# Copying two accumulator banks on two engines: the second values bank moves from VectorE to ScalarE

### What does this kernel compute?

```python
xn = _layernorm(x, axis=-1)                 # x: (4, 4096, 1024)
q = split_heads(xn @ Wq) + pos[None, None]  # 16 heads of 64
k = split_heads(xn @ Wk) + pos[None, None]
v = split_heads(xn @ Wv)
scores = jnp.einsum('bhqd,bhkd->bhqk', q, k) * DIM_K ** (-0.5)
scores = jnp.where(causal_mask[None, None], m_inf, scores)
attn = jax.nn.softmax(scores, axis=-1)
s = jnp.einsum('bhqk,bhkd->bhqd', attn, v).transpose(0, 2, 1, 3).reshape(B, S, E) @ Wo
gate, up = xn @ wg.T, xn @ wu.T             # hidden 3072, dequantised weights
g = _silu((_silu(gate) * up) @ wd.T)
out = x + s * g
```

### What does the change do?

At the end of a block VectorE copies `av[0]` alone, and ScalarE copies `av[1]`, in a new function `empty_second`, which stands in ScalarE's order behind the exponential two steps after the block's last step. There it waits for the last values matmul and until the block before has been scaled. The semaphore `av_read1` counts its copies; whoever waited for two counts of `av_read` waits for one of each.

```diff
@@ tensor, values(k)
-                            tensor.wait_ge(av_read, 2 * block_of(k))
+                            tensor.wait_ge(av_read, block_of(k))
+                            tensor.wait_ge(av_read1, block_of(k))
@@ scalar
                 def log_sum(blk, hd):
                     if hd == 0:
-                        scalar.wait_ge(av_read, 2 * (blk + 1))
+                        scalar.wait_ge(av_read, blk + 1)
...
                     else:
+                        scalar.wait_ge(av_read1, blk + 1)
                         scalar.activation(rs[64:128, :], avs[1][0:64, :], AF.Ln).then_inc(ln_done, 1)
+
+                def empty_second(k):
+                    blk = block_of(k)
+                    scalar.wait_ge(av_done, k + 1)
+                    if blk >= 1:
+                        scalar.wait_ge(ao_done, blk)
+                    scalar.copy(avs[1][:], av[1][:]).then_inc(av_read1, 1)
@@ scalar, for k in range(NSTEP), behind the exponential of step k
+                    if k >= 2 and is_last(k - 2):
+                        empty_second(k - 2)
...
+                empty_second(NSTEP - 1)
                 log_sum(NP * NJ - 1, 0)
@@ vector
-                    for hd in range(2):
-                        vector.tensor_copy(avs[hd][:], av[hd][:]).then_inc(av_read, 1)
+                    vector.tensor_copy(avs[0][:], av[0][:]).then_inc(av_read, 1)
 
                 def block_scaled(blk):
                     p, j = blk // NJ, blk % NJ
                     vector.wait_ge(rs_done, blk + 1)
-                    vector.wait_ge(av_read, 2 * (blk + 1))
+                    vector.wait_ge(av_read, blk + 1)
+                    vector.wait_ge(av_read1, blk + 1)
```

More of the change, by code:

```diff
@@ L325, in build_program @@
                                               sem("av_done"))
+        av_read1 = sem("av_read1")
         av_read, ln_done, rs_done, ao_done = (sem("av_read"), sem("ln_done"), sem("rs_done"),
```

### What does the profiler show before the change?

The page is one execution under the profiler, slowest core; times in us unless marked ns, Lnnn a source line. Parts: engine busy times, 40 slices in busy tenths (PEclk is TensorE's granted clock), DMA queues, the critical chain, the costliest instruction groups (busy, mean ns, idle before and its releaser), DMA issues.

```text
span 1412.8 us, 22402 instructions; the slowest of 8 cores (1406.5 to 1412.8 us)
## 1 busy us (share of the span) xinstructions
PE 1318.8 (93%) x7272; PEld 597.4 (42%) x7272; DVE 603.5 (43%) x1339; ACT 743.3 (53%) x802; POOL 43.8 (3%) x66
## 2 busy tenths in 40 slices
PE   3899999999999999899999999999999998987997
PEld 1444444444444444544444444444444444332333
DVE  5736455464311112544353443443533534333545
ACT  1322221221111110067888888787888887888772
POOL 1000000010000002000000000000000000000000
PEclk9999999999999999999999999999999999999999
DMA  9433242424334442000000100000000000007885
GB/s 252 109 51 83 53 99 36 99 42 64 49 83 93 80 92 52 16 16 1 16 1 1 31 1 1 16 1 16 1 1 16 1 1 16 1 8 181 228 206 155
DMA packets 31245, 80.22 MB, mean 57 GB/s; under 512 B 3744, under 2 KB 3872, under 8 KB 31008
## 3 DMA queue, kind: packets, MB, share of 16 engines
q1 hardware_dynamic: 23184, 50.37, 12.6%
q0 software_dynamic: 7520, 28.31, 12.4%
q10 hardware_dynamic: 432, 0.10, 0.0%
HBM read 90.31 MB, written 16.78 MB: 76 GB/s over the span
## 4 chain that ended last, share of the span: by engine, by line
PE 82%; ACT 7%; issue 5%; DVE 4%; DMA 2%; DVEq 0%; ACTq 0%; POOL 0%; SPq 0%; POOLq 0%
PE sc L454 16%; PE av L559 14%; PE sc L538 10%; PE pf L496 10%; PE sc L478 8%; PE pf L504 8%; PE av L454 8%; ACT ex L639 5%; PE pf L525 4%; PE av L478 4%; DVE avs L805 1%; DMA wgu<-wgu 1%; ACT rs L626 1%; DMA xo<-x_own 1%; ACT xn L589 1%
## 5 line engine op out<-in xcount | busy, mean ns | idle before, releaser
L639 ACT ACTIVATE ex<-sc,bias 128x1024 bf16<-128x1024 f32 x544 | 578.8, 1113 | 198.7 <-PE sc L538 196.8
L559 PE MATMUL av<-ex,vv 128*128 128x512 bf16 (+3 forms) x1280 | 285.5, 349 | 17.6 <-DVE avs L805 9.8
L454 PE MATMUL sc<-xn,wgu 128*128 128x512 bf16 x1024 | 230.5, 383 | 7.2 <-ACT xn L589 4.0
L538 PE MATMUL sc<-qq,kk 64*128 64x512 bf16 (+3 forms) x1280 | 193.1, 351 | 25.5 <-ACT ex L639 23.6
L496 PE MATMUL pf<-xn,wqk_s 128*128 128x512 bf16 x768 | 195.0, 381 | 7.4 <-DVE vv L752 5.5
L559 PEld LDWEIGHTS av<-ex,vv 128*128 128x128 bf16 x1280 | 117.2, 98 | 139.8 <-issue 43.1
L454 PEld LDWEIGHTS sc<-xn,wgu 128*128 128x128 bf16 x1024 | 100.2, 99 | 127.9 <-issue 12.4
L504 PE MATMUL pf<-wv,xn 128*128 128x256 bf16 x1024 | 131.9, 273 | 3.7 <-DVE vv L752 3.6
L538 PEld LDWEIGHTS sc<-qq,kk 64*128 64x128 bf16 x1280 | 56.2, 93 | 174.1 <-issue 167.6
L606 ACT ACTIVATE tg<-sc 128x512 f32<-128x512 f32 x64 | 38.3, 598 | 164.4 <-PE sc L454 164.4
L454 PE MATMUL av<-xn,wgu 128*128 128x512 bf16 x512 | 117.4, 383 | 1.2 <-ACT xn L589 1.2
(11 more groups left out here) (63 smaller groups left out, 739.2 us busy)
## 6 DMA issues: line engine op xcount, KB each, us to landing
wgu<-wgu POOLq DMA_DIRECT2D x24, 512.0 KB, 6.5
xo<-x_own SPq DMA_DIRECT2D x16, 512.0 KB, 16.1
xr<-x_oth SPq DMA_DIRECT2D x16, 512.0 KB, 6.6
g_spill<-ag SPq DMA_DIRECT2D x32, 256.0 KB, 3.2
gs<-g_spill SPq DMA_DIRECT2D x32, 256.0 KB, 6.9
xs<-x_t SPq DMA_DIRECT2D x32, 256.0 KB, 7.1
out_t<-os SPq DMA_DIRECT2D x32, 256.0 KB, 5.2
wd<-wd POOLq DMA_DIRECT2D x8, 768.0 KB, 9.0
```

The costliest lines, as they stand in the source:

```text
L454: mm = tensor.matmul(dst, wgu[hc % 4][:, first + ec * 128:first + (ec + 1) * 128], xn_group(q)[:, ec, :], start=(ec == 0), stop=(ec == EC ...
L538: mm = tensor.matmul(sc[k % 2][:, hd * 512 + c0:hd * 512 + c0 + w], kk[p % 2][hd * 64:(hd + 1) * 64, slot * 128:(slot + 1) * 128], qq[p % ...
L559: mm = tensor.matmul(av[hd][:, q0:q0 + w], vv[p % 4][:, slot, hd * 64:hd * 64 + 128], ex[k % 4][:, hd * 512 + c0:hd * 512 + c0 + w], start ...
L639: scalar.activation(ex[k % 4][:], sc[k % 2][:], AF.Exp, scale=SM, bias=bias[:, NJ * p + j:NJ * p + j + 1]).then_inc(exp_done, 1)
```

### How long did it take before?

| | us |
|---|---|
| measured, median of 3 (lowest) | 1417.81 (1417.24) |
| profiled execution, slowest core: span | 1412.8 |
| TensorE matmuls busy | 1318.8 (93%) |
| ScalarE busy | 743.3 (53%) |
| VectorE busy | 603.5 (43%) |
| the 64 copies `avs<-av`, median of one | 0.682 |
| TensorE's chain share, whole span | 82% |

### What was expected?

Attention was taken as loading both TensorE and ScalarE, VectorE not. Gains of 5 us at short block ends and 1 to 2 us for masks or fills, less about 4 us lost, summed to minus 3 us: 1415 us, range 1407 to 1423.

### Did it help?

The edit hardly moved the run time (-0.37%).

| | before | after |
|---|---|---|
| measured, median of 5 (lowest), us | 1417.24 (1414.63) | 1410.03 (1409.75) |
| ratio, 95% interval | | 0.9963 (0.9951 to 0.9974) |
| profiled execution, slowest core: span, us | 1412.8 | 1408.2 |
| ScalarE busy / VectorE busy, us | 743.3 / 603.5 | 759.4 / 585.2 |

A forecast was written before the change was run, and what follows sets the result against it.

The forecast's parts named there:

- the gain at the eight ends of short blocks: Attention, short block ends: copies side by side let the values matmul start some 0.66 us sooner; eight ends give 5 us.
- 1 to 2 us more where the second copy pushes a mask or a fill behind it: Attention, VectorE's order: masks or fills behind the second copy come sooner once it moves; allowed 1 to 2 us of gain.
- 0.6 us at a quarter of the other 24 ends: Attention, other 24 block ends: ScalarE's copy delays needed exponentials perhaps a quarter of the time, 6 times 0.6, about 4 us lost.
- The strongest way to the other side: Attention, long block ends: exponentials form the chain, 24 copies each delay scores by 0.6 us; 1427 us; slower by over 2%: 0.02.

### Why was the prediction right, and which terms were off?

The prediction was a gain of 3 us, and 5.2 us (3.7 to 6.9) were measured. The main cause is shown: at the ends of blocks with 5 and 21 steps TensorE waited for VectorE's second copy or for a cast queued behind it, and ScalarE sat idle there, so moving the copy took 6.3 us out of attention; at the ends of 13 and 29 steps the same copy pushed an exponential back and cost 2.9 us. With the copy moved at the first two kinds of ends alone the gain in attention was 6.0 us, with the copy moved at the other two alone attention became 2.7 us longer.

- *The prediction put the gain at the eight ends of short blocks at 5 us, 0.66 us each, since TensorE waits for the banks there.* The mechanism was right: the gain stayed at 3.2 us when an addition of 0.68 us was put on VectorE in the place of the copy it had lost, so it is the two banks emptied side by side that pays. The size was off. Seven such ends gave 0.5 us each and the first pair 0.1 us, 3.6 us in all. Two copies on VectorE overlap and take 1.29 us, a lone one 0.69 us, so 0.60 us could be saved at most. The values matmul then started 0.36 us behind the end of the lone copy, where it had started 0.25 us behind the end of the pair; the reason for that stays open.
- *It allowed 1 to 2 us more where the second copy pushes a mask or a fill behind it.* Right in kind, too small: 2.7 us behind the ends of 21 steps, where a cast on VectorE frees a fill buffer 0.4 us sooner. With the addition on VectorE this gain was gone (+0.1 us).
- *It expected the copy to cost 0.6 us at a quarter of the other 24 ends, 4 us in all, because the second logarithm, in a like place, stood in the chain for about 17 of its 32 lengths.* The sum was near, the picture was not. At 8 of these ends (21 steps) the copy is free. At the 16 others it nearly always costs, but only some 0.2 us each, since the exponential had to wait for its scores for most of the copy's length anyway: a place in the chain did not mean that the full length was lost. With a copy of about this length added on ScalarE to the kernel before, and nothing taken from VectorE, the loss was the same 3.0 us and the device time rose by 0.17% (0.08 to 0.27).
- *The strongest way to the other side*, the full 0.6 us lost at all 24 ends, did not happen at any kind of end.

These terms give -3.4 us of attention in the median core, close to the forecast of -3. That is partly luck: the gain at the short blocks was put 1.4 us too high, the gain by VectorE's shorter queue about 1 us too low, and the loss 1 us too high by a wrong picture. The device time gained more than attention, and the traces show three things behind this that the prediction did not have.

The first is the clock in the kernel before. Two of its eight cores, the slowest among them, lost a further 1.2 us behind one end of the seventh pair (the block behind it took 19.6 instead of 18.4 us). TensorE had stood still for 1.78 us waiting for the copies, and then ran at half clock (first the matmul that ends the stop; then stretches, with their length, the busy us of PE, PEld, DVE, ACT, POOL with counts, and the granted clock):

```profile
1199.24 0.59 PE L559 MATMUL av<-ex,vv 128*128 128x512 bf16 x2 [1.78 <-DVE avs L805]
```

```profile
1199.00:1200.00 1.00, 0.76 (x6) 0.24 (x6) 0.00 (x0) 0.00 (x0) 0.00 (x0) 1.00 0.00 0
...
1201.00:1202.00 1.00, 1.00 (x4) 0.29 (x2) 0.01 (x1) 1.00 (x2) 0.00 (x0) 0.50 0.00 0
1202.00:1203.00 1.00, 1.00 (x4) 0.29 (x2) 0.90 (x2) 0.98 (x2) 0.00 (x0) 0.50 0.00 0
```

After the change the same wait is 1.35 us and the clock stays full:

```profile
1197.16 0.59 PE L561 MATMUL av<-ex,vv 128*128 128x512 bf16 x2 [1.35 <-DVE avs L817]
```

The second lies behind the last block end, where the logarithms, the scaling and the rest of the output projection hang on the copies and nothing hides them. The first logarithm used to wait for both copies; with two semaphores it waits for VectorE's alone, and starts 0.84 instead of 1.44 us behind the start of VectorE's copy. TensorE's stop ahead of the rest of the output projection fell from 2.80 to 2.27 us in every core. The kernel before, then the kernel after:

```profile
1386.42 0.63 ACT L624 ACTIVATE rs<-avs 64x512 f32<-64x512 f32 x1 [2.95 <-DVE avs L805]
...
1391.07 17.40 PE L525 MATMUL pf<-ao,wo_s 128*128 128x512 bf16 x72 [2.80 <-DVE os L785]
```

```profile
1381.79 0.63 ACT L626 ACTIVATE rs<-avs 64x512 f32<-64x512 f32 x1 [0.28 <-DVE avs L817]
...
1386.50 17.40 PE L526 MATMUL pf<-ao,wo_s 128*128 128x512 bf16 x72 [2.27 <-DVE os L798]
```

With an addition on VectorE, or a copy on ScalarE, that this logarithm had to wait for, the stop was 2.87 and 2.86 us.

The third is the clock behind that stop. In the kernel before it fell to 0.50 in all eight cores, and the 72 matmuls took up to 17.40 us; after the change it fell in four of eight, and in the four others they took 15.71 us. This is one of them:

```profile
1384.27 15.71 PE L526 MATMUL pf<-ao,wo_s 128*128 128x512 bf16 x72 [2.27 <-DVE os L798]
```

From the last block end to the end of the kernel the median core took 27.9 us before and 27.0 us after. How the three add up in the slowest core differs from run to run, so the 5.2 us are not divided among them here.

### What carries over to other kernels?

A unit of work that is moved to a "busier" engine is priced at each place where it lands: here the same copy of 0.59 us was free at half of the places and cost some 0.2 us at the others, by where that engine was idle and not by its busy share. And a wait can be shortened by moving an instruction that does not release it: look at what stands *behind* the moved instruction in its old engine's order. When one semaphore becomes two, look as well at who now waits for less: at the last block end that gave 0.5 us that nobody had planned. Sums per kind of place, taken over all cores' timelines, resolve differences of 1 us that the device time of the slowest core does not.

### What was not expected of the hardware?

- Stops of TensorE of 1.8 to 2.9 us were followed by a fall of its clock from 2.4 to 1.2 GHz (granted 0.50), and the same stop did this in some cores and not in others. In the seventh pair a stop of 1.78 us did so in two of eight cores of the kernel before. With ScalarE's copy at the ends of 13 and 29 steps alone, where the stop was 1.85 us, two of eight cores lost the same 1.2 us; with a needless copy added on ScalarE to the kernel before, where the stop was again 1.78 us, none did. In the three profiles with the shorter stop of 1.35 us none of the 24 cores did. Ahead of the rest of the output projection the clock fell in 21 of 24 cores in the three profiles with a stop of 2.8 to 2.9 us, and in 14 of 24 in the three with 2.27 us. In the eighth pair, where a stop of 1.4 us and one of 1.8 to 2.7 us stand close together, it fell in all 48 cores of the six profiles. The Trainium skill, "TensorE: Matmul & The Clock Gate", section "What's actually happening", says that the gate goes by how busy TensorE has lately been; the trace agrees in that the drops came with these stops.
- Two copies of 128x512 from PSUM on VectorE took 1.29 us together, and one alone 0.69 us: neighbours overlap by 0.08 to 0.09 us.
